# A graph network on one core: one column in every block of 32 fetched row by row, not in every second block

**Profiler page.** One profiled execution on the slowest core, in us unless ns is written; L12 is line 12 of the kernel. 1 busy time (PEld: TensorE's weight loads), 2 busy tenths in 40 slices (PEclk: granted clock), 3 DMA queues, 4 the chain that ended last, 5 costly groups with the idle time before them and its releaser, 6 DMA issues. The chain is left out here.

```text
span 9126.5 us, 145860 instructions
## 1 busy us (share of the span) xinstructions
PE 6737.9 (74%) x31891; PEld 3708.2 (41%) x31891; DVE 5348.7 (59%) x12220; ACT 759.4 (8%) x1951; POOL 6731.0 (74%) x6467
## 2 busy tenths in 40 slices
PE   3111128888886799959997799959996799959994
PEld 1000017777775444434443444434443344424441
DVE  4444434444443677657675667756675667757774
ACT  2000011111111400010000100010001100010000
POOL 4777768888887477767777777767777677767776
PEclk7555557777776899979998899979997899979997
DMA  5444435555554433333333333333334333333334
GB/s 187 158 159 159 159 97 78 76 79 76 76 76 72 121 117 116 117 97 117 116 117 109 100 117 119 118 94 117 117 118 121 113 117 116 116 107 119 119 117 124
DMA packets 577190, 1037.11 MB, mean 114 GB/s; under 512 B 158085, under 2 KB 415697, under 8 KB 522771
## 3 DMA queue, kind: packets, MB, share of 16 engines
q0 software_dynamic: 299264, 420.06, 22.1%
q1 hardware_dynamic: 265409, 610.43, 18.7%
q10 hardware_dynamic: 12156, 3.38, 0.2%
HBM read 489.43 MB, written 552.42 MB: 114 GB/s over the span
## 5 line engine op out<-in xcount | busy, mean ns | idle before, releaser
L1015 POOL DMA_INDIRECT WORK<-table,stage x5152 | 4951.5, 961 | 1816.3 <-issue 1537.4
L1207 PE MATMUL bank<-TF,XF 128*128 128x512 bf16 x14700 | 4463.6, 386 | 442.3 <-DVE TF L1106 440.7
L1207 PE MATMUL bank<-TF,Z 128*128 128x512 bf16 x7350 | 2831.1, 385 | 0.0
L1207 PEld LDWEIGHTS bank<-TF,XF 128*128 128x128 bf16 x14700 | 1447.5, 99 | 2231.4 <-DVE TF L1106 319.1
L1106 DVE TENSOR_TENSOR TF<-AF,bank 128x3584 bf16<-128x3584 bf16 x1050 | 2115.6, 2015 | 237.2 <-PE bank L1207 234.1
L1133 DVE SCALAR_TENSOR_TENSOR WORK<-WORK,RESET 128x128 f32<-128x128 f32 x2928 | 1029.5, 352 | 949.7 <-DMA WORK<-table,stage 474.4
L1399 POOL DMA_INDIRECT acc<-TOT,stage x832 | 1304.1, 1567 | 271.4 <-issue 203.1
L1133 DVE SCALAR_TENSOR_TENSOR WORK<-WORK,KEEP 128x128 f32<-128x128 f32 x2296 | 805.8, 351 | 1002.7 <-DMA WORK<-table,stage 728.7
L1207 PEld LDWEIGHTS bank<-TF,Z 128*128 128x128 bf16 x7350 | 729.4, 99 | 899.7 <-issue 57.5
L1184 PE MATMUL bank<-S,ones_bf 2*128 2x512 bf16 x208 | 125.2, 603 | 917.9 <-DVE FT L1142 579.1
L1591 DVE SCALAR_TENSOR_TENSOR BASE<-bank,WEIGHT,BASE 128x128 f32<-128x128 f32 x832 | 236.2, 344 | 761.1 <-PE bank L1474 758.1
(11 more groups left out here) (254 smaller groups left out, 3654.6 us busy)
## 6 DMA issues: line engine op xcount, KB each, us to landing
run_rows<-WORK SPq DMA_DIRECT2D x357, 1024.0 KB, 4.4
WORK<-table,stage POOLq DMA_INDIRECT x5152, 2.6
WORK<-table ACTq DMA_DIRECT2D x4608, 0.5 KB
WORK<-table SPq DMA_DIRECT2D x4608, 0.5 KB
fill_rows<-Z SPq DMA_DIRECT2D x52, 1024.0 KB, 4.2
WORK<-fill_rows SPq DMA_DIRECT2D x104, 512.0 KB, 3.8
table<-TF SPq DMA_DIRECT2D x56, 384.0 KB
AF<-src_keys SPq DMA_DIRECT2D x150, 128.0 KB, 3.3
```

The costliest lines, as they stand in the source:

```text
L1015: pool.indirect_dma_start(RUN[:, b, k, :], None, table, table_row(table, stage[:, b, k:k + 1]))\
L1207: i = nc.tensor.matmul(bank(2 + h)[:, 0:BATCH], PIECES[n][:, c * PART + k, :], OHOT[:, ((h + 1) * CHUNKS + c) % 2, k, :], start=c + k + n ...
```

**Old kernel.**

| what | value |
| --- | --- |
| median of 3 runs | 9144.52 us (9141.01 to 9146.32) |
| profiled execution, time / span | 9128.32 us / 9126.5 us |
| TensorE matmul busy | 6737.9 us (74%) |
| VectorE busy | 5348.7 us (59%) |
| ScalarE busy | 759.4 us (8%) |
| GpSimd busy | 6731.0 us (74%) |
| GpSimd gathers, line 1015 | 5152 |
| single-row transfers, SyncE / ScalarE | 4608 / 4608 |
| mean granted TensorE clock | 0.83 |

**Reference program.**

```python
msg = H[src] * norm[:, None]
out = jax.ops.segment_sum(msg, dst, num_segments=n)
...
msg = diff @ tw.T + tb + phi[dst]
agg = jax.ops.segment_max(msg, dst, num_segments=x.shape[0])
...
h = jnp.maximum(_layernorm(x, axis=-1), 0.0)
x = x + _L2_gnn_ref(h, src, dst, L2_gnn_theta_w, L2_gnn_theta_b, L2_gnn_phi_w, L2_gnn_phi_b)
```

**Patch.** Column 15 of both blocks of a round, rather than of the first alone, is fetched by single-row transfers (after the first round). SyncE and ScalarE issue 64 of each block's 128. Registers are loaded 32 at a time, so each engine issues four groups of 32 in a round: SyncE one behind each store, ScalarE two in each half. Semaphores and the index row are doubled, one for each block of the round.

```diff
-SHARE = P // 2
-REGS = 16
+REGS = 32
+SHARE = 2 * REGS
...
             if k == SOLO and not leaders:
-                return T // COLS - (ROUNDS - 1)
+                return 2
...
-            def alone(eng, regs, first, n, s):
-
-                for a in range(first, first + n, REGS):
-                    eng.reg_load(regs, SOLO_I[0:1, 0, a:a + REGS])
-                    for k in range(REGS):
-                        row = eng.snap(regs[k], min_val=0, max_val=N_PAD - 1)
-                        eng.dma_start(RUN[a + k:a + k + 1, 0, SOLO, :], table[ds(row, 1), :]).then_inc(s, 16)
+            def alone(eng, regs, h, first, n, s):
+
+                eng.reg_load(regs[0:n], SOLO_I[0:1, h, first:first + n])
+                for k in range(n):
+                    row = eng.snap(regs[k], min_val=0, max_val=N_PAD - 1)
+                    eng.dma_start(RUN[first + k:first + k + 1, 2 * h, SOLO, :], table[ds(row, 1), :]).then_inc(s[h], 16)
+
+            def free(eng, it, h):
+
+                hold(eng, solo_in[h], it * 16 + 16)
+                hold(eng, stored[2 * h], it * 16 + 16)
+                hold(eng, reduced, it * SPAN + h * COLS + HALF + 1)
...
-                        if hybrid and (j % COLS >= OWN or j == SOLO) and not (first and j < COLS):
+                        if hybrid and (j % COLS >= OWN and not (first and j < COLS) or j % COLS == SOLO and not first):
                             continue
...
-                        if not last:
-                            solo(it, h)
+                        if h == 1 and not last:
+                            solo(it, 0, 1)
+                            solo(it, 1, 0)
+                        elif h == 0:
+                            solo(it, 1, 1)
+                            if not last:
+                                solo(it, 0, 0)
...
-                        elif hybrid and j == SOLO and not first:
-                            dve.wait_ge(solo_sp, it * (16 * SHARE))
-                            dve.wait_ge(solo_act, it * (16 * (P - SHARE)))
+                        elif hybrid and slot == SOLO and not first:
+                            dve.wait_ge(solo_sp[h], it * (16 * SHARE))
+                            dve.wait_ge(solo_act[h], it * (16 * (P - SHARE)))
...
+                def load_solo(it, h):
+
+                    sp.dma_start(SOLO_I[:, h, :], solo_rows[ds(it * 2 + h + 2, 1), :]).then_inc(solo_in[h], 16)
+
                 def solo(it, b):
 
-                    if b == 1:
-                        hold(sp, solo_in, it * 16 + 16)
-                        hold(sp, stored[0], it * 16 + 16)
-                        hold(sp, reduced, it * SPAN + HALF + 1)
-                    if b > 0:
-                        alone(sp, regs, (b - 1) * REGS, REGS if b < BUFS - 1 else SHARE - 2 * REGS, solo_sp)
+                    h, part = (0, b - 1) if 1 <= b <= 2 else (1, (b + 1) % BUFS)
+                    if part == 0:
+                        free(sp, it, h)
+                    alone(sp, regs, h, part * REGS, REGS, solo_sp)
...
-                        if hybrid and not last:
+                        if hybrid and b % 2 == 0 and not last:
+                            load_solo(it, b // 2)
+                        if hybrid and (not last and not (first and b == 0) or last and b == 0):
                             solo(it, b)
```

More of the change, by code:

```diff
@@ L292, in gnn_kernel @@
         onehot, oh_used = sem("onehot"), sem("oh_used")
-        solo_in = sem("solo_in")
-        solo_sp, solo_act = sem("solo_sp"), sem("solo_act")
+        solo_in = [sem(f"solo_in{i}") for i in range(2)]
+        solo_sp = [sem(f"solo_sp{i}") for i in range(2)]
+        solo_act = [sem(f"solo_act{i}") for i in range(2)]
         e_copied, e_turned = sem("e_copied"), sem("e_turned")
@@ L1045, in act_part, with solo @@
                 regs = [act.alloc_register(f"row_act{total.patches}_{k}") for k in range(REGS)] if hybrid else []
[L1047 to L1055, removed]
+                def solo(it, h, part):
+                    if part == 0:
+                        free(act, it, h)
+                    alone(act, regs, h, SHARE + part * (REGS), REGS, solo_act)
                 def mixed(it, first=False, last=False):
@@ L1078, in act_part @@
                         act.copy(PIECES[n][:, gsl(g), :], TBL[:, gsl(g), :]).then_inc(split, 1)
-                solo(0, 0)
+                solo(0, 0, 0)
                 mixed(0, first=True)
@@ L1121, in body @@
                             row = bank(4 + h)[:, (slot - OWN) * P:(slot - OWN + 1) * P]
-                        elif hybrid and j == SOLO and not first:
-                            dve.wait_ge(solo_sp, it * (16 * SHARE))
-                            dve.wait_ge(solo_act, it * (16 * (P - SHARE)))
+                        elif hybrid and slot == SOLO and not first:
+                            dve.wait_ge(solo_sp[h], it * (16 * SHARE))
+                            dve.wait_ge(solo_act[h], it * (16 * (P - SHARE)))
                         elif hybrid and slot == SOLO:
-                            dve.wait_ge(landed[slot], base[slot] + it * 16 + (16 if h == 0 else 32))
+                            dve.wait_ge(landed[slot], base[slot] + 16 * (h + 1))
                         elif hybrid and slot >= OWN:
@@ L1244, in load_keys @@
                                  .rearrange("(a n) -> a n", a=1).to_broadcast([P, BATCH])).then_inc(keys_in[h], 16)
-                    if h == 0:
-                        sp.dma_start(SOLO_I[:, 0, :], solo_rows[ds(m, 1), :]).then_inc(solo_in, 16)
                 regs = [sp.alloc_register(f"row_sp{total.patches}_{k}") for k in range(REGS)] if hybrid else []
+                def load_solo(it, h):
+                    sp.dma_start(SOLO_I[:, h, :], solo_rows[ds(it * 2 + h + 2, 1), :]).then_inc(solo_in[h], 16)
                 def solo(it, b):
-                    if b == 1:
-                        hold(sp, solo_in, it * 16 + 16)
-                        hold(sp, stored[0], it * 16 + 16)
-                        hold(sp, reduced, it * SPAN + HALF + 1)
-                    if b > 0:
-                        alone(sp, regs, (b - 1) * REGS, REGS if b < BUFS - 1 else SHARE - 2 * REGS, solo_sp)
+                    h, part = (0, b - 1) if 1 <= b <= 2 else (1, (b + 1) % BUFS)
+                    if part == 0:
+                        free(sp, it, h)
+                    alone(sp, regs, h, part * REGS, REGS, solo_sp)
                 def restore():
@@ L1266, in restore, with body @@
                             sp.dma_start(X[:, gsl(g), :], group_rows(x_rows, g)).then_inc(x_back, 16)
-                def body(it, last=False):
+                def body(it, first=False, last=False):
                     for b in range(BUFS):
@@ L1282, in body @@
                         if last and b == BUFS - 1:
-                            for first, n in tail:
-                                store(c, b, first, n)
+                            for at, n in tail:
+                                store(c, b, at, n)
                         else:
                             store(c, b, 0, HALF)
-                        if hybrid and not last:
+                        if hybrid and b % 2 == 0 and not last:
+                            load_solo(it, b // 2)
+                        if hybrid and (not last and not (first and b == 0) or last and b == 0):
                             solo(it, b)
@@ L1293, in sp_part @@
                     load_keys(1, 1)
-                body(0)
+                body(0, first=True)
                 sp.addr_align(256, max_nops=8)
```

**After the run.** The edit cost 6.6% of the run time.

| | before | after |
| --- | --- | --- |
| median | 9145.33 us (8 runs) | 9750.65 us (9741.47 to 9761.96, 8 runs) |
| ratio to before | 1 | 1.0663 (1.0652 to 1.0675) |
| profiled execution | 9128.32 us | 9743.05 us |
| GpSimd gathers | 5152 | 5080 |
| single-row transfers, SyncE / ScalarE | 4608 / 4608 | 9216 / 9216 |

The account below looks back on a forecast made before the run. SyncE was to bound the round, at 71.6 us against today's 69.0 us under GpSimd's pace. Over 72 rounds, 72 x (71.6 - 69.0) us = 187 us more, giving 9330 us, range 9150 to 9510 us.

Parts of the forecast that it names:

- So SyncE needs about 72 us: SyncE's round of 64 columns: four quarters make 68.4 us, other loads and steps 3.5 us; above GpSimd's 67.8 us.
- the rest: In SyncE's round: two index-row loads, two key loads and the steps to the next store, about 3.5 us together.
- VectorE, and TensorE behind it, wait in every round, locked to SyncE: Next block's key load, behind 32 row transfers, is issued about 17 us later and lands 3.3 us after that.
- ScalarE fits: ScalarE, with 128 issues and its copies in a round, was to need 60 to 64 us.
- 72 x 1.25 = 90 us less, if GpSimd stays the bound: One gather of 1.25 us removed in each of 72 rounds of the six passes saves 90 us.
- The way to the other side: The 3.4 us behind a store shrinks or overlaps, SyncE fits 67.8 us: about 9055 us; chance of over 0.2% faster 0.16.

**Why the prediction was wrong.**

The direction and the engine were right, the size was not: the forecast was 187 us more, 9330 us (9150 to 9510), and the change cost 605 us, 9750.65 us.

- **Main cause.** SyncE's own program became the longest thing in a round. A round of 64 columns went from 69.4 us, paced by GpSimd's gathers, to 79.7 us, all of it SyncE's: 54.0 us of issuing 128 row transfers, 20.0 us between stores and first rows (mostly four loads of 32 registers, 4.0 us each), 2.6 us of other steps and 3.2 us at the loop's edge. Before, SyncE waited 26.0 us of the round for VectorE; now it waits for nobody. With 64 of SyncE's 128 rows left out of each round, and half of its registers with them, the kernel took 9068.6 us; with three of its four register loads left out and all transfers kept (three groups then fetch rows of the wrong number), 9141.74 us; with 64 of ScalarE's 128 rows left out, 9741.61 us.
- **The step that failed: "So SyncE needs about 72 us".** This was the sum of SyncE's work in a round, and three of its terms were too small. From a store to the first row it took 3.4 us before and was put at 3.9 us with 32 registers; it is 5.0 us, 4.4 us more in a round (1 us of this is the two index-row loads, which the prediction counted with the rest). The issues were put at 52.8 us and are 54.0. The rest was put at about 3.5 us and is 5.8, as the loop's edge, which cost 0.3 us behind the branch before, costs 2.7 us behind it now. Together that is 7.8 us a round. The terms add up to 71.9 us, of which 71.6 were used. As only what exceeds GpSimd's pace is paid, an error of 11% in SyncE's length made the loss of a round four times as large, 10 us in place of 2.6. In the whole it is three times, because the forecast took 72 rounds to pay it and 60 do in full.
- **What the trace before would have given.** SyncE's own work was 43.4 us of the round (69.4 less 26.0 of waits). The 36.3 us that came on top are 26.9 us for 64 more rows at 0.42 us; 6.0 us in the four register loads, 15.9 us in place of 9.9; 2.4 us behind the branch; and 1 us of smaller steps. The rows could be priced beforehand. The longer register loads on SyncE and the longer branch occur nowhere in the trace before.
- **"VectorE, and TensorE behind it, wait in every round, locked to SyncE".** This happened: VectorE waited 13.8 us for keys in the round looked at. But it was the way the delay showed, not what made it. With the key loads ahead of the rows, the time was still 9672.79 us, and TensorE waited for ScalarE's copy instead.
- **"ScalarE fits".** It does not bind: halving its rows changed nothing. How long its own round is, put at 60 to 64 us, was not measured.
- **"72 x 1.25 = 90 us less, if GpSimd stays the bound".** Right in kind: with SyncE's rows halved the kernel was 0.73% (0.52 to 0.95%) faster than before, about 74 us in medians.
- **The way to the other side**, SyncE fitting into 67.8 us, did not come about: even with three register loads taken away and the keys issued early, its round was 70.4 us.

How the cost divides inside SyncE is shown by an experiment for the register loads alone. The loop's edge was not taken away by itself, but it follows the length of the loop body in all eight kernels and on two engines. From the closing branch to the next instruction SyncE takes 0.3 us (median of the trips) in the two kernels in which it has 64 row transfers in the body, and 2.5 us in the six with 128. ScalarE takes 0.25 us in the three with 64, and 2.5 to 3.7 us in the five with 128. That the instructions are being fetched in this time is a reading, from the packets of the instruction queue.

**What to carry to other kernels.**

Before giving an issuing engine more transfers, find how long its own program is: the length of a round less the engine's own waits in it. Issues, register loads and the loop's edge do not count as busy time on the profile page, so the page does not show it. Then add the new work. In this case the sum was short by a tenth; if such an error would carry it over the pace of the engine that bounds, do not expect a saving. When an in-order queue is full, the wait that the profile puts first (here for keys) is where the delay surfaces; look at the queue that issued what was waited for, and whether it ever rests.

**What the runs showed of the hardware.**

- A register load's time depends on what stands before it: 16 registers took SyncE 2.8 to 3.0 us behind a store of 1 MB and 1.23 us behind row transfers; 32 took it 4.0 us behind a store, and 3.0 us where a key load and an index-row load stood between. On ScalarE, 16 took 1.25 us and 32 took 2.14 us, so (2.14 - 1.25) / 16 = 0.056 us for each more. The Trainium skill, "Runtime: NRT & Kernel Launch", section "Instruction fetch mechanics", gives about 200 ns a register even in bulk; these are loads from SBUF, and for them the measurement decides: 1.25 / 16 = 0.08 us a register on ScalarE, and on SyncE behind a store 2.9 / 16 = 0.18 and 4.0 / 32 = 0.13 us.
- The branch that closes a loop cost 0.3 us on SyncE with 64 row transfers in the body (some 240 recorded instructions) and 2.5 us in the median with 128 (435); in the round shown it was 2.7 us. With both SyncE's and ScalarE's bodies long the instruction queue moved 966 packets; with ScalarE's rows halved 648, with SyncE's halved 643, before 326: some 320 for each long body.
- Leaving a register load out did not free its whole time: 4.0 us less of loading brought about 3 us, as the 32 transfers behind it took 14.5 us instead of 13.5 (medians of the groups with and without a load).
